# Two transformer layers: the product of the squares with ones behind the values of the older unit

### What is the reference?

```python
def rmsnorm(x, w):
    xf = x.astype(jnp.float32)
    var = jnp.mean(xf * xf, axis=-1, keepdims=True)
    return (w * (xf * jax.lax.rsqrt(var + EPS))).astype(x.dtype)
...
q = rmsnorm(q, gq)
k = rmsnorm(k, gk)
scale = 1.0 / np.sqrt(HD)
scores = jnp.einsum('bnhd,bmhd->bhnm', q, k) * scale
attn = jax.nn.softmax(scores.astype(jnp.float32), axis=-1).astype(q.dtype)
out = jnp.einsum('bhnm,bmhd->bnhd', attn, v).reshape(b, n, H * HD)
return out @ Wo + bo
```

### Which lines change?

In each slot, TensorE's four matmuls that sum the squares come after the weighted values of unit U-2; the wait for the squares' low part moves with them.

```diff
                     project_values(b, u % 2).then_inc(v_done, 1)
+                if live(U - 2):
+                    values(U - 2, (u - 2) % 4)
+                if live(U):
                     pe.wait_ge(sq_lo_done, U + 1)
                     for k in range(2):
                         nc.tensor.matmul(pQK[:, k, :], ones_r[:], sq_hi[:, k, :], start=True, stop=False)
                         ins = nc.tensor.matmul(pQK[:, k, :], ones_r[:], sq_lo[:, k, :], start=False, stop=True)
                     ins.then_inc(n_done, 1)
-                if live(U - 2):
-                    values(U - 2, (u - 2) % 4)
                 if u in (1, 2) and live(4 * t - 4):
```

### What does the profiler show before the change?

One profiled execution on the slowest core, in us unless ns is written; L12 is line 12 of the kernel. 1 busy time (PEld: TensorE's weight loads), 2 busy tenths in 40 slices (PEclk: granted clock), 3 DMA queues, 4 the chain that ended last, 5 costly groups with the idle time before them and its releaser, 6 DMA issues. The chain is left out here.

```text
span 2749.8 us, 41402 instructions
## 1 busy us (share of the span) xinstructions
PE 2683.6 (98%) x14090; PEld 2299.0 (84%) x14090; DVE 1761.2 (64%) x2670; ACT 1748.2 (64%) x2614; POOL 649.5 (24%) x393
## 2 busy tenths in 40 slices
PE   8999999999999999969999999999999999998999
PEld 6888888888888888857888888888888888886777
DVE  4455555555555555566777777777777777775665
ACT  2666666666666666637777787777777787772332
POOL 4433333333333333321111111110111111102331
PEclk9999999999999999989999999999999999999999
DMA  2211111111111111010000000000000000003221
GB/s 115 100 53 49 56 58 49 49 57 58 58 58 58 58 58 58 28 51 8 32 31 31 31 31 31 16 14 31 31 31 31 31 31 31 8 15 107 92 92 46
DMA packets 40064, 128.40 MB, mean 47 GB/s; under 512 B 5280, under 2 KB 5408, under 8 KB 39648
## 3 DMA queue, kind: packets, MB, share of 16 engines
q1 hardware_dynamic: 40032, 128.00, 13.4%
HBM read 125.88 MB, written 2.10 MB: 47 GB/s over the span
## 5 line engine op out<-in xcount | busy, mean ns | idle before, releaser
L47 PE MATMUL pQK<-xT_hi,w_hi 128*128 128x512 f32 x1024 | 409.2, 400 | 4.3 <-DVE xT_lo L117 2.0
L49 PE MATMUL pQK<-xT_hi,w_lo 128*128 128x512 f32 x1024 | 401.7, 392 | 0.0
L48 PE MATMUL pQK<-xT_lo,w_hi 128*128 128x512 f32 x1024 | 400.6, 391 | 0.0
L47 PE MATMUL pV<-wv_hi,xT_hi 128*128 128x256 f32 x1024 | 292.8, 286 | 0.0
L49 PE MATMUL pV<-wv_hi,xT_lo 128*128 128x256 f32 x1024 | 289.6, 283 | 0.0
L48 PE MATMUL pV<-wv_lo,xT_hi 128*128 128x256 f32 x1024 | 289.5, 283 | 0.0
L967 POOL TENSOR_TENSOR w_lo<-raw,w_hi 128x512 fp32r<-128x512 f32 x64 | 82.0, 1302 | 764.2 <-ACT w_hi L999 764.2
L507 POOL TENSOR_TENSOR sq_acc<-sq_acc,sq 128x512 f32<-128x512 f32 x64 | 82.6, 1291 | 761.1 <-ACT sq L563 761.1
L47 PEld LDWEIGHTS pQK<-xT_hi,w_hi 128*128 128x128 f32 x1024 | 193.8, 189 | 42.4 <-issue 3.1
L49 PEld LDWEIGHTS pQK<-xT_hi,w_lo 128*128 128x128 f32 x1024 | 193.5, 189 | 41.8
L627 DVE TENSOR_TENSOR pr<-pS,decay 128x512 f32<-128x512 f32 (+1 forms) x128 | 73.9, 619 | 238.7 <-PE pS L49 236.5
(11 more groups left out here) (220 smaller groups left out, 7225.4 us busy)
## 6 DMA issues: line engine op xcount, KB each, us to landing
raw<-in_w SPq DMA_DIRECT2D x32, 768.0 KB, 4.4
raw_v<-in_v SPq DMA_DIRECT2D x32, 512.0 KB, 5.3
raw_o<-in_o SPq DMA_DIRECT2D x32, 512.0 KB, 4.2
raw<-in_w SPq DMA_DIRECT2D x32, 512.0 KB, 5.8
sw<-in_sum_w SPq DMA_DIRECT2D x32, 336.0 KB, 2.9
sm<-in_sum_m SPq DMA_DIRECT2D x32, 336.0 KB, 3.4
acc<-in_fw SPq DMA_DIRECT2D x14, 512.0 KB, 3.6
acc<-in_fm SPq DMA_DIRECT2D x14, 512.0 KB, 4.5
```

Source lines behind the costliest of these rows:

```text
L47: nc.tensor.matmul(dst, a_hi, b_hi, start=first, stop=False)
L48: nc.tensor.matmul(dst, a_hi, b_lo, start=False, stop=False)
L49: return nc.tensor.matmul(dst, a_lo, b_hi, start=False, stop=last)
```

### How long did it take before?

| what | value |
|---|---|
| time, median of 3 runs | 2754.05 us (2753.82 to 2757.01) |
| profiled execution, its own time | 2751.62 us |
| its span | 2749.8 us |
| TensorE busy | 2683.6 us (98%) |
| VectorE busy | 1761.2 us (64%) |
| ScalarE busy | 1748.2 us (64%) |
| GpSimd busy | 649.5 us (24%) |
| granted clock of TensorE, mean | 0.992 |

### What happened to the run time?

Change in run time: +4.6%.

The changed kernel takes 2879.82 us (median of 4 runs, 2879.40 to 2880.41) against 2753.94 us of the kernel before in the same comparison: a ratio of 1.046, 95% interval 1.0447 to 1.0472, or 126 us more.

The account below looks back on a forecast made before the run. TensorE bounds the stage; after the change the loop through ScalarE and VectorE binds. 3 + 2.2 + 2.1 + 2.1, some 9 us per pair of heads, over 15 to 16 pairs about 140 us: 2892 us, range 2848 to 2925.

Parts of the forecast that it names:

- The gain: TensorE's wait for the low part of the squares, once per pair of heads, removed: 7.7 us in all.
- The values were said to wait for g_lo: TensorE's values, moved up, wait for VectorE's g_lo: u = 0 loses 0.65 us, the next slot about 0.3 us.
- The loop through ScalarE and VectorE: Slots without output: the product starts about 2.8 us later, the last pt_lo ends late; the loop binds, about 2.2 us per slot.
- the additions behind the late normalised queries and keys: Slots with output: four residual additions of 0.68 us on VectorE, after qkn and ahead of the transposes, cost about 2.1 us.
- ScalarE's weight splits: Slot without output where ScalarE's weight splits come into the loop as well: 3 us instead of about 2.2 us.
- The way by which the time could have ended on the other side: Loop slack swallows the delay, g_lo early enough: only the 7.7 us wait goes, 2746 us; faster by over 0.2%: 0.03.

### Why the prediction held, and which terms of it were off

The main cause of the 126 us: the product that sums the squares now comes twelve matmuls, about 2.8 us, later, and what is made of its sums (the root on ScalarE, then on VectorE the normalised queries and keys, the low parts and the residual additions) has less than that to spare before TensorE needs it. With the old order of TensorE kept and only the reading of the sums put off to the end of the weighted values, the kernel took 2847.88 us, 94 us more than before. The rest is a direct wait: the values, now ahead of the product, write into the buffer pG, and VectorE has not yet made g_lo, the low part of the values before them, from it. With g_lo made earlier in the changed kernel it took 2841.37 us, 38.5 us less. (The two parts exceed 126 us by the old wait for the low part of the squares, about 7 us, which the first of these runs keeps.)

Point by point:

- The gain was said to be at most TensorE's wait for the low part of the squares, 7.7 us. Right: that wait left the steady state (14 stalls, 7.0 us of weight loads), and much larger ones came. One stall at the start of the attention, 3.4 us of weight loads, stayed.
- The values were said to wait for g_lo, so that u = 0 (the first of the four slots of a pair of heads) loses 0.65 us, and the next slot about 0.3 us. Right for u = 0: its weight load ahead of the values waits 1.17 us, and 0.50 us of the old wait are gone. In u = 1 it waits 0.57 us, more than was said, and in the other two slots about 0.25 us; in all 33.4 us in 60 slots. The late loop is not what makes these waits long: with the product only half as late, where the loop's waits all but vanish, they are 1.18, 0.56, 0.25 and 0.24 us.
- The loop through ScalarE and VectorE was said to bind in slots without output, at 2.2 us. Right: from u = 0 to u = 1 the slot grew by 2.45 us. In it, three weight loads ahead of the scores wait 1.96 us for the last low parts of the probabilities; most of the rest is the direct wait.
- In slots with output, the additions behind the late normalised queries and keys were to cost 2.1 us. The slots grew by 1.87 and 1.81 us, but the additions are not all of that: with them moved ahead in the changed kernel the time fell to 2835.23 us, 44.6 us less, about 1.5 us for each of some 30 such slots. So this term was about 0.6 us too large; the remaining 0.3 us in each is the wait for g_lo, for which the sum had no term there.
- The term that was most too large: 3 us where ScalarE's weight splits come into the loop, from u = 3 to u = 0. The slot grew by 1.85 us. The splits were counted as an addition to the loop; the trace shows them beside it. In the changed kernel ScalarE's high part of the squares, made behind the splits, ends at 2089.15 us, and VectorE is busy with the maxima until 2089.39 us, so its next step, the low part of the squares, waits for nothing.

The weight loads ahead of the values over four slots of the changed kernel, from u = 2 on (u = 2, 3, 0, 1), with the wait in brackets:

```profile
2048.81 0.19 PEld L47 LDWEIGHTS pG<-pt_hi,v_hi 128*128 128x128 f32 x1 [0.25 <-issue]
2072.59 0.19 PEld L47 LDWEIGHTS pG<-pt_hi,v_hi 128*128 128x128 f32 x1 [0.24 <-issue]
2091.93 0.19 PEld L47 LDWEIGHTS pG<-pt_hi,v_hi 128*128 128x128 f32 x1 [1.17 <-issue]
2110.66 0.19 PEld L47 LDWEIGHTS pG<-pt_hi,v_hi 128*128 128x128 f32 x1 [0.57 <-issue]
```

Summed, these terms make 9.4 us per pair of heads, and 7.98 were measured; 1.15 of the 1.4 us between them lie in the slot with the splits. Over 15.5 pairs that is 18 us too much; the forecast rounded 9.4 to 9 us, which took about 6 of them back, and so the predicted 2892 us came out 12 us too long. That it is so near is in part luck: by cause, the additions were counted at 4.2 us per pair and gave back about 3 when moved, while the wait for g_lo, described but given no term of its own in the sum, gave back 38.5 us, about 2.5 us per pair.

The way by which the time could have ended on the other side, a loop with slack enough, did not come about, but it was close: with only half the delay (the product after six of the twelve matmuls) the kernel took 2792.90 us, and TensorE's waits for the loop (for the low parts of the probabilities and for the additions) fell from 109 to 9 us. What then remained was almost wholly the direct wait for g_lo, 37.3 us.

With both orders of VectorE turned in the changed kernel (g_lo earlier, additions earlier) it took 2797.51 us: 82.3 us back, within 1 us of the sum of the two alone. The 44 us that this still lacks to the kernel before are mainly the scores' wait for the last low parts of the probabilities, 46.8 us of weight loads, with 11.1 us ahead of the transposes for the scaled probabilities. No run took that wait away by itself; it is read from its row.

### What carries over to other kernels?

Before moving work behind other work on a busy engine, ask two things of the trace: what the piece moved up waits for (here g_lo, which in the kernel before ended 0.9 us after TensorE was ready, in the first slot of a pair), and how much slack the results of the piece moved down have, by following them through the other engines until they are needed again. A first measure of it is the pauses of the engine on the way: VectorE's stretch from the normalised queries and keys to the last low part of the probabilities took 7.25 us before and 6.24 us packed, so about 1 us of pauses in a slot without output. The runs only bracket the slack itself: a delay of 1.4 us was nearly free (9 us of loop waits), and one of 2.8 us came back in every round of the loop (109 us). VectorE's and ScalarE's busy shares of 64% do not tell this: in the changed kernel, at 61%, they set the pace without being full.

### What did the runs show of the hardware?

A wait added on ScalarE can move a table load. Ln and the Exp behind it each have a load of 1.28 us in every slot. With the old order of TensorE and one wait more ahead of Ln, the load came after the wait, where it had been hidden ahead of it; with one wait in the place of the other it was hidden again. These two kernels put Ln behind the same end of the weighted values and differ by that one wait: 2948.06 against 2847.88 us. The 1.28 us in each of some 62 slots are about 79 us; in the slower one the projections also wait for the Ln that reads their buffer, 28.4 us in its matmul rows, where the faster one lists 1.3 us.

The Trainium skill, page "ScalarE: Activation LUTs", section "What ACT_TABLE_LOAD costs", gives about 1283 ns for the load and some 1380 ns more for a drain. The trace agrees on the load, 1.28 us in each table load shown above; the drain is not seen here: in the kernel before, Ln ends at 2033.08 and Exp starts at 2034.39 us, 1.31 us with the load within it, and here the measurement decides.

VectorE's sq_lo (the low part of the squares) over 128x1024 takes 1.21 us in most slots, but in u = 0 it takes 2.03 us in the kernel before and 1.81 us in the changed one. There it ran beside a low part of GpSimd (o_lo, from 2011.68 us on for 3.52 us before, from 2090.05 us on for 3.71 us after). No run isolated that. The 0.6 us that it takes longer in the changed kernel is the size by which the direct wait in u = 0, 1.17 us, exceeds that in u = 1, 0.57 us.
